# More places for staged keys and queries, half-size stages, padded rows and a new order in a two-layer attention kernel

## The diff under test

The places for staged data become a ring: three halves of keys (`KS`) and six groups of queries (`QS`), and the two DRAM buffers become two of each, for batches of even and odd number. The stages `pc`, `lgT`, `hid` and `eo` become words of half the size (a second half stays in the bank of the first), P6 becomes three words. The maxima and the ones move from rows 72 to 74 to rows 125 to 127, the rows between hold zeros, which POOL writes once with nine memsets (`zer`), and `tile` and `unit` now read 125 and 128 rows. `vtile` holds its heads nine columns apart instead of 32; the 32-column window of a head then covers columns of its neighbours, whose sums are not read. All lists of `ORDER` are written anew.

```diff
+VC = DH + 1
+VW = (NH - 1) * VC + QT
+KS, QS = 3, 6
+HH = NH // 2
+STEPS = {"pv": PV, "hid": 2, "eo": 2, "pc": 0, "lgT": 0}
-        vtile = sb("vtile", [P, 2, SC, NH, QT])
+        vtile = sb("vtile", [P, 2, SC, VW])
-        q_st = sb("q_st", [P, NH, T], BF16)
-        k_st = sb("k_st", [P, NH, S], BF16)
+        q_st = sb("q_st", [P, QS, GH, T], BF16)
+        k_st = sb("k_st", [P, KS, HH, S], BF16)
-        q_scr = nc.dram_tensor("q_scr", (NP, DH, NH, T), BF16, kind="Internal").ap()
-        k_scr = nc.dram_tensor("k_scr", (DH, NP, NH, S), BF16, kind="Internal").ap()
+        q_scr = nc.dram_tensor("q_scr", (2, NP, DH, NH, T), BF16, kind="Internal").ap()
+        k_scr = nc.dram_tensor("k_scr", (2, DH, NP, NH, S), BF16, kind="Internal").ap()
+        def k_place(b, half):
+            return (2 * b + half) % KS
+        def q_place(b, g):
+            return (NG * b + g) % QS
+        def k_user_before(b, half):
+            n = 2 * b + half - KS
+            return ("unit", n // 2, NH * (n % 2 + 1) - 1) if n >= 0 else None
+        def q_user_before(b, g):
+            n = NG * b + g - QS
+            return ("unit", n // NG, 2 * GH * (n % NG + 1) - 1) if n >= 0 else None
             def k_out(b, j):
-                if b > 0:
+                if b > 1:
                     for half in range(2):
-                        sp.wait_ge(s_kst[half], 16 * NP * b)
+                        sp.wait_ge(s_kst[b % 2][half], 16 * NP * (b // 2))
...
             def q_in(b, g):
                 heads = slice(g * GH, (g + 1) * GH)
-                if b > 0:
-                    sp.wait_ge(*of("unit", b - 1, 2 * GH * (g + 1) - 1))
+                if NG * b + g < QS:
+                    sp.wait_ge(*all_of("zer", range(2 * KS, 2 * KS + QS // 2)))
+                if q_user_before(b, g):
+                    sp.wait_ge(*of(*q_user_before(b, g)))
...
+            def ones():
+                sp.wait_ge(*of("vt0"))
+                sp.wait_ge(*all_of("zer", range(2 * KS)))
+                rows = NP * HH * S // T
+                sp.dma_start(k_st[P - NP:P, 0:2, :, :], onesb[0:2 * rows, :]).then_inc(s_ones, 16)
+                sp.dma_start(k_st[P - NP:P, 2:3, :, :], onesb[0:rows, :]).then_inc(s_ones, 16)
...
+            def unused_rows(i):
+                if i < 2 * KS:
+                    rows = k_st[:, i // 2, GH * (i % 2):GH * (i % 2 + 1), :].rearrange("p h t -> p (h t)")
+                else:
+                    q = 2 * (i - 2 * KS)
+                    rows = q_st[:, q:q + 2, :, :].rearrange("p q h t -> p (q h t)")
+                G.memset(rows.bitcast(F32), 0.0).then_inc(s["zer"], 1)
...
-            def hid_(b, k):
-                o = room("hid", b, k)
+            def hid_(b, z):
+                o = room("hid", b, z) if z % 2 == 0 else bank("hid", b, z - 1)
...
-                mm(o, q_st[0:KR, h, t * P:(t + 1) * P], k_st[0:KR, h, :]).then_inc(s["tile"], 1)
+                mm(o, q_st[0:P - NP, q_place(b, g), h % GH, t * P:(t + 1) * P],
+                   k_st[0:P - NP, k_place(b, h // HH), h % HH, :]).then_inc(s["tile"], 1)
...
-                    last = mm(o[:, j * T:(j + 1) * T], k_st[0:KR + NP, h, c * P:(c + 1) * P], q_st[0:KR + NP, h, :])
+                    last = mm(o[:, j * T:(j + 1) * T], k_st[:, k_place(b, h // HH), h % HH, c * P:(c + 1) * P],
+                              q_st[:, q_place(b, g), h % GH, :])
...
-                        last = mm(o[j * QT:(j + 1) * QT, 0:T], vtile[:, b % 2, c, g * GH + j, :],
+                        last = mm(o[j * QT:(j + 1) * QT, 0:T], vtile[:, b % 2, c, (g * GH + j) * VC:(g * GH + j) * VC + QT],
```

Of the new PE list, the beginning, one stretch in the middle and the end:

```diff
+        P1@6 P3@7 ctxT.0@3 P2@2 nxT.0@3 P5@0 P4@1 qm.0@2 P5g@6 s0.0.0@2 P6@5 s0.0.1@3 P6b P6c p0T.0.0@2 P5c@4 P5b@7
...
+        unit.0.31@5 tile.1.11@7 tile.1.12@2 pv.0.4@6 pv.0.5 tile.1.13@1 xqT.2@5 tile.1.14@2 tile.1.15@3 tile.1.16@4
+        tile.1.17@7 qproj.2@5 pc.3.0@0 tile.1.18@6 tile.1.19@5 pc.3.1 tile.1.20@7 tile.1.21@2 tile.1.22@3 lgT.3.0@1
+        hid.3.2@0 rows.1.1@5 lgT.3.1 tile.1.23@2 tile.1.24@5 tile.1.25@4 hid.3.3 tile.1.26@2 tile.1.27@7 pv.0.6@5
+        pv.0.7 tile.1.28@2 tile.1.29@4 tile.1.30@7 oT.0.1@1 tile.1.31@5 hid.3.4@6 hid.3.6@2 hid.3.5 rows.1.0@4
+        hid.3.0@7 tile.2.0@5 tile.2.1@3 hid.3.1 tile.2.2@2 tile.2.3@5 oT.0.0@4 rows.1.3@1 tile.2.4@6 tile.2.5@3
+        tile.2.6@0 unit.1.0@7 eo.3.2@1 unit.1.1@2 unit.1.2@5 eo.3.3 unit.1.3@4 unit.1.4@7 unit.1.5@0 unit.1.6@2
...
+        rows.3.3@6 unit.3.16@7 unit.3.17@1 unit.3.18@0 unit.3.19@4 unit.3.20@2 unit.3.21@3 unit.3.22@7 pv.3.2@5
+        unit.3.23@3 pv.3.3 unit.3.24@0 unit.3.25@2 unit.3.26@4 unit.3.27@6 unit.3.28@0 unit.3.29@7 unit.3.30@3
+        unit.3.31@6 pv.3.4@1 pv.3.5 pv.3.6@4 pv.3.7 onT.2@0 oT.3.0@7 oT.3.1@5 out.2@6 onT.3@1 out.3@5""",
```

More of the change, by code:

```diff
@@ L44 @@
     "pe": """
[L45 to L84, removed]
@@ new lines @@
+        eo.1.0@2 eo.1.2@1 eo.1.1 eo.1.3 kproj.1@6 s0.2.1@7 ctxT.3@0 p0T.2.0@5 qm.3@1 vproj.1@2 s0.3.0@6 hkvT.3@1
+        p0T.2.1@4 s0.3.1@3 kproj.2@0 tile.0.0@2 tile.0.1@5 tile.0.2@7 tile.0.3@6 xqT.1@4 tile.0.4@1 tile.0.5@2
+        tile.0.6@3 tile.0.7@0 pc.2.0@6 pc.2.1 qproj.1@7 tile.0.8@0 tile.0.9@4 tile.0.10@3 tile.0.11@2 hid.2.4@6
+        tile.0.12@7 tile.0.13@1 hid.2.0@5 kproj.3@7 tile.0.14@2 rows.0.0@3 hid.2.5 tile.0.15@7 tile.0.16@1 hid.2.1
+        tile.0.17@3 tile.0.18@2 lgT.2.0@1 hid.2.2@6 unit.0.0@2 unit.0.1@7 hid.2.3 unit.0.2@4 unit.0.3@2 unit.0.4@3
@@ new lines @@
+        lgT.2.1 unit.0.5@7 unit.0.6@0 tile.0.19@3 hid.2.6@5 unit.0.7@0 tile.0.20@2 rows.0.1@6 tile.0.21@1
+        tile.0.22@7 p0T.3.0@3 tile.0.23@0 tile.0.24@6 tile.0.25@2 tile.0.26@4 tile.0.27@7 tile.0.28@3 pv.0.0@0
+        pv.0.1 unit.0.8@7 unit.0.9@3 unit.0.10@5 unit.0.11@0 unit.0.12@6 unit.0.13@1 unit.0.14@7 eo.2.2@3
+        tile.0.29@7 tile.0.30@0 rows.0.2@4 tile.0.31@6 tile.1.0@2 tile.1.1@5 eo.2.3 unit.0.15@7 tile.1.2@4
+        tile.1.3@1 p0T.3.1@0 tile.1.4@6 eo.2.0@7 tile.1.5@1 unit.0.16@4 tile.1.6@2 eo.2.1 unit.0.17@0 unit.0.18@6
@@ new lines @@
+        tile.2.27@5 tile.2.28@2 tile.2.29@0 unit.2.3@7 unit.2.4@6 unit.2.5@4 unit.2.6@2 unit.2.7@3 tile.2.30@7
+        tile.2.31@0 out.0@4 rows.2.2@3 onT.1@5 vproj.2@1 unit.2.8@2 unit.2.9@6 unit.2.10@7 out.1@5 unit.2.11@3
+        unit.2.12@0 tile.3.0@1 rows.2.3@4 tile.3.1@2 tile.3.2@5 tile.3.3@7 tile.3.4@0 tile.3.5@4 tile.3.6@1
+        tile.3.7@3 tile.3.8@2 unit.2.13@6 pv.2.0@4 pv.2.1 unit.2.14@1 tile.3.9@6 tile.3.10@5 unit.2.15@7 tile.3.11@0
+        unit.2.16@4 unit.2.17@3 unit.2.18@1 unit.2.19@5 unit.2.20@7 unit.2.21@0 unit.2.22@4 unit.2.23@1 tile.3.12@2
@@ L144 @@
-        k_out.2.1 q_in.2.0 k_in.2.0 k_in.2.1 k_in.2.2 q_in.2.1 mrow.1.2 mrow.1.3 q_in.2.2 k_in.2.3 k_in.2.4 k_in.2.5
-        q_in.2.3 mrow.2.0 k_out.3.1 k_out.3.0 k_out.3.2 store.0 mrow.2.1 k_in.3.0 k_in.3.1 q_out.3.0 q_out.3.1
-        q_out.3.2 mrow.2.2 k_in.3.2 q_in.3.0 q_in.3.1 mrow.2.3 store.1 q_in.3.2 k_in.3.3 k_in.3.4 k_in.3.5 q_in.3.3
-        mrow.3.0 mrow.3.1 mrow.3.2 mrow.3.3 store.2 store.3""",
+        ones brows k_out.0.0 k_out.0.1 k_out.0.2 k_in.0.0 k_in.0.1 k_in.0.2 k_in.0.3 k_in.0.4 k_in.0.5 q_out.0.0
@@ L148 @@
+        q_out.3.2 mrow.2.1 q_in.3.0 q_in.3.1 q_in.3.2 mrow.2.2 mrow.2.3 store.0 store.1 q_in.3.3 k_in.3.3 k_in.3.4
+        k_in.3.5 mrow.3.0 mrow.3.1 mrow.3.2 mrow.3.3 store.2 store.3""",
 }
@@ L436, in _ @@
                 load_x(b)
-            sp.wait_ge(*of("vt0"))
-            sp.dma_start(k_st[KR:KR + NP, :, :], onesb[0:NP * NH * S // T, :]).then_inc(s_ones, 16)
-            tasks = dict(k_out=k_out, q_out=q_out, k_in=k_in, q_in=q_in, mrow=mrow, brows=brows, store=store)
+            tasks = dict(k_out=k_out, q_out=q_out, k_in=k_in, q_in=q_in, mrow=mrow, brows=brows, ones=ones, store=store)
             for kind, numbers, _ in tokens("sp"):
@@ L588, in values @@
                 act.wait_ge(*of("vproj", b))
[L589 removed]
+                A.copy(vtile[:, b % 2, :, 0:NH * VC].rearrange("p c (h d) -> p c h d", d=VC)[:, :, :, 0:DH],
+                       bank("vproj", b).rearrange("p (c h d) -> p c h d", c=SC, h=NH))\
                     .then_inc(s["vt"], 1)
@@ L721, in cond_columns, with cond_columns_too @@
                 pe.wait_ge(s_w1c, 16)
+                pe.wait_ge(*of("p4a"))
+                for z in range(4):
+                    last = mm(o[:, z * B:(z + 1) * B], w1[:, 2, z // RC, z % RC * P:(z % RC + 1) * P],
+                              cols[:, R_COND:R_COND + B])
+                last.then_inc(s["prep"], 1)
+            def cond_columns_too():
+                o = bank("P6")
                 pe.wait_ge(s_gw1, 32)
-                pe.wait_ge(*of("p4a"))
                 cond = cols[:, R_COND:R_COND + B]
-                for z in range(NZ):
+                for z in range(4, NZ):
                     lhsT = gw1[:, 2, :] if z == NZ - 1 else w1[:, 2, z // RC, z % RC * P:(z % RC + 1) * P]
```

296 lines of the change are left out of this document (162 added, 134 removed).

## The program it belongs to

```python
# layer 0: one attention over the raw context, three experts, a gate
nx       = layer_norm(x) * gamma + beta
evidence = softmax((nx @ Wq) @ (c @ Wk).T * 128**-0.5) @ (c @ Wv)
combined = concat([nx, evidence, broadcast(cond)])
probs    = softmax(combined @ router_W + router_b)               # 3 experts
h        = silu(combined @ e_w1 + e_b1)                          # 3 x 256
routed   = sum(probs * (h @ e_w2 + e_b2))
g        = sigmoid(silu(combined @ gate_w1 + gate_b1) @ gate_w2 + gate_b2)
x        = x + g * (routed @ out_w + out_b)
# layer 1: 16 heads of 8, scale and shift of both inputs from silu(cond)
q        = ada_ln(x, cond) @ Wq + bq
k, v     = split(ada_ln(c, cond) @ Wkv + bkv)
out      = softmax(q @ k.T / sqrt(8)) @ v                        # per head
x        = x + out @ Wp + bp
```

## Baseline

| what | us |
|---|---|
| median of three runs | 216.54 |
| the three runs | 212.78, 216.99, 216.54 |
| the execution that was profiled | 214.47 |
| its span, first to last instruction | 212.5 |
| outside the span (214.47 - 212.5) | 1.97 |

### Profiler output for the unedited kernel

The page is one execution under the profiler, slowest core; times in us unless marked ns, Lnnn a source line. Parts: engine busy times, 40 slices in busy tenths (PEclk is TensorE's granted clock), DMA queues, the critical chain, the costliest instruction groups (busy, mean ns, idle before and its releaser), DMA issues.

```text
span 212.5 us, 4379 instructions
## 1 busy us (share of the span) xinstructions
PE 199.9 (94%) x1538; PEld 136.1 (64%) x1538; DVE 157.5 (74%) x465; ACT 114.2 (54%) x251; POOL 44.4 (21%) x61
## 2 busy tenths in 40 slices
...
PEclk9975999999999999999999999999999999857995
...
GB/s 124 318 345 18 7 26 49 163 71 66 37 111 3 2 1 0 17 130 67 28 78 80 125 148 2 28 114 103 26 66 130 69 114 26 4 3 3 26 0 25
DMA packets 12148, 14.63 MB, mean 69 GB/s; under 512 B 1893, under 2 KB 9887, under 8 KB 11551
## 3 DMA queue, kind: packets, MB, share of 16 engines
...
q10 hardware_dynamic: 58, 0.01, 0.0%
...
## 4 chain that ended last, share of the span: by engine, by line
PE 68%; DVE 12%; ACT 9%; DMA 5%; issue 3%; SPq 1%; ACTq 0%; DVEq 0%
PE ps L665 61%; ACT probs L630 8%; DVE mx L1222 8%; PE ps L668 7%; DMA q_st<-q_scr 3%; DMA c_sb<-in_ctx 1%; DMA q_st<-mT 1%; DVE hT L1145 0%; DVE ve L1188 0%; ACT o_sb L637 0%; SPq L389 0%; DVE yacc L1152 0%; DVE mr L1241 0%; DVE mparts L1239 0%; DVE yacc L1157 0%
## 5 line engine op out<-in xcount | busy, mean ns | idle before, releaser
L1222 DVE TENSOR_REDUCE mx<-ps 128x1 f32<-128x512 f32 x128 | 80.9, 681 | 9.3 <-PE ps L665 9.0
L630 ACT ACTIVATE probs<-ps 128x512 f32<-128x512 f32 x128 | 65.6, 614 | 8.6 <-PE ps L665 8.2
L665 PE MATMUL ps<-q_st,k_st 75*128 75x256 bf16 x256 | 35.7, 283 | 1.3 <-ACT probs L630 0.5
L665 PE MATMUL ps<-k_st,q_st 72*128 72x512 bf16 x128 | 36.0, 389 | 0.4
L665 PE MATMUL ps<-probs,vtile 128*32 128x256 f32 x512 | 32.0, 397 | 0.6 <-ACT probs L630 0.4
L665 PEld LDWEIGHTS ps<-q_st,k_st 75*128 75x128 bf16 x256 | 23.5, 101 | 12.5 <-issue 3.4
L665 PEld LDWEIGHTS ps<-probs,vtile 128*32 128x32 f32 x512 | 16.1, 113 | 14.1 <-issue 2.9
L665 PEld LDWEIGHTS ps<-k_st,q_st 72*128 72x128 bf16 x128 | 11.9, 99 | 13.3 <-ACT probs L630 3.7
L601 ACT ACTIVATE tz<-ps 128x512 f32<-128x512 f32 (+1 forms) x16 | 8.7, 546 | 16.7 <-PE ps L665 16.6
L637 ACT COPY o_sb<-ps 128x256 f32<-128x256 f32 x16 | 6.2, 385 | 21.0 <-PE ps L665 20.8
L665 PE MATMUL ps<-nxT,w 128*128 128x256 f32 x48 | 14.3, 380 | 0.0
...
## 6 DMA issues: line engine op xcount, KB each, us to landing
...
```

The lines of the kernel that those rows point to most:

```text
L630: A.activation(probs[:, g % 2, j, half * 2 * T:(half + 1) * 2 * T], bank("unit", b, u), ACT.Exp)\
L665: return nc.tensor.matmul(out, lhsT, rhs, start=start, stop=stop)
L1222: V.tensor_reduce(mx[:, b, t, h:h + 1], bank("tile", b, i), AX_X, ALU.max, negate=True)\
```

## A guess before measuring

PE was taken as the busy engine (199.9 of 212.5 us), with loss at half clock. 212.5 - 3.3 - 1.7 - 0.6 + 0.3 + 0.3 = 207.5 us of span, with 1.97 outside 209.5; range 203.5 to 217.

## On the chip

Run time went down by 4.3%.

The kernel after takes 205.5 us (median of four runs, 203.88 to 205.93); the kernel before took 216.08 us (four runs, 212.78 to 216.99). The ratio is 0.9565, with a 95% interval of 0.9458 to 0.9671: faster, by 10.6 us in the medians where 7.0 were forecast. The profiled execution took 205.5 us, its span 203.7.

What follows compares the result with a forecast made beforehand.

Steps and rivals of the forecast that it cites:

- Padded rows: Tiles and units on 125/128 rows keep TensorE's clock full from 184.1 to 194.4 us: -3.3 us, bounds 0 and -3.6.
- Order anew: All lists reordered, tiles moved ahead: 0 us, as PE has little idle time; bounds -2.9 and +6.7.
- bound of -2.9: Most the new order could gain: PE's idle time between 64.2 and 184.1 us.
- Halves: pc, lgT, hid, eo in twice the words: nothing by itself; lets short words stand between.
- P6 in three words: Splitting the 28 small matmuls halves the loss of the early half clock (to 20.3 us): -1.7 us.
- Staging: Staging in a ring removes SP's waits for the last unit and the read-back: -0.6 us, bounds 0 and -2.9.
- Memsets: Nine zero-writing memsets on POOL may hold up DVE before the first tile: +0.3 us, bounds 0 and 7.9.
- Packed vtile and pv: Packed vtile: nothing, same matmul columns and rows. pv: fewer joined pairs and one torn apart, +0.3 us.
- the sign that no wait of PE would name it: Sign of being right: no PE wait that names q_st or k_st.
- the first (the padding does not hold the clock): Rival: the late half clock among tiles and units stays, 212.8 us; chance 0.17.
- The second (tiles too far ahead): Rival: 28 tiles without a unit before unit.1.0 fill DVE and idle PE, 221.3 us; chance 0.13.
- The third (the order does more, 204.9): Rival: the early clock fall goes altogether and the middle's idle time is used, 204.9 us; chance 0.20.

Runs made afterwards that it cites:

- o_pad: The kernel after with the old order of its lists, rows kept at 125/128: 211.43 us, ratio 0.9816 to the kernel before.
- o_tight: The kernel after with the old order and tiles and units on 72/75 rows again: 217.1 us, ratio 1.009 to the kernel before.
- a_tight: The kernel after, new order kept, with tiles and units on 72/75 rows again: 205.56 us, ratio 0.9555 to the kernel before.
- a_zer2: The kernel after with each of POOL's nine memsets done twice: 205.65 us, ratio 0.9556 to the kernel before.
- a_gap_bare: a_gap with 72/75 rows and without the nine memsets and the waits for them: 202.53 us, ratio 0.9419 to the kernel before.
- a_gap: The kernel after with P5c, P5b and ctxT.2 moved between s0.0.1, P6b and P6c: 202.61 us, ratio 0.9564 to the kernel before.
- a_mxhalf: The kernel after with each row maximum taken over half of the columns: 205.23 us, ratio 0.9528 to the kernel before.

## Review

### Why the prediction was right, and where it was not

The direction and most of the size came true (205.5 against 209.5, inside the range), but not for the reasons with the largest terms. A term of -3.3 was 0, one of 0 was the largest, and that the sum still fell into the range is in part luck.

*Padded rows, -3.3.* As a statement on the old order it holds: o_pad against o_tight is 136.8 - 133.2 = 3.6 us in the middle of the profiles, with ACT (busy 14.83 of 15.5 us in the last batch of o_pad) the limit that was named, and 5.7 in the medians. As a term of this change it is 0. The step that failed is to give the late clock to one part when another part of the change, the order, holds it as well (clock 0.981 to 0.992 in a_tight without padding). The rule of the Trainium skill weighed there ("TensorE: Matmul & The Clock Gate", "Part 1: The HAM clock gate") speaks of how busy PE was; o_pad and o_tight differ in rows alone, and their clocks differ, so here the measurement decides. One reading of the rows was loose: the `pv` behind which the clock came back begin at 190.31, and the clock stayed at half for 4.1 us of them (190.3 to 194.4).

*Order anew, 0.* The largest miss: -5.9 us at padded rows (211.43 to 205.5; 5.8 against a_zer2 on the same chip), -11.5 without (217.1 to 205.56). The bound of -2.9 was PE's idle time in the windows, and it was no bound. At full clock the old order idles for 4.7 us. Of the 8.1 us between the middles of o_pad and after, idle time explains 4.7 - 1.2 = 3.5, and 2.3 are words moved over its ends (the first tile 1.9 us later, the tail 0.4 longer). The last 2.3 are in time shown as busy, where waits can hide; that was not followed further.

*Halves, nothing by itself.* True of o_tight, where they stand side by side. In this new order they carry 4.7 us. The sentence that they let short words stand between was there, without a price.

*P6 in three words, -1.7.* The early half clock did shrink from 6.8 to 3.4 us in the profile after the earlier trace rows, which looks like a hit. It cannot count as one: equal lists show either length.

*Staging, -0.6.* Not seen: PE still waits 0.6 us, now for `k_st`, so the sign that no wait of PE would name it failed as well. With the old order no gain shows (o_tight). The new order needs the ring, since tile.2.0 stands ahead of unit.1.0, and before no key of batch 2 was staged until unit.1.15 had read its place; that follows from the lists, and the ring was not taken out by itself.

*Memsets, +0.3.* No larger cost shows (205.65 with twice as many, and a_gap_bare without any is as fast as a_gap), but one sign was wrong: there was a PE wait behind them, 0.75 us. The rule of the Trainium skill that VectorE, in certain modes, and GpSimd exclude each other for a whole instruction ("SBUF — State Buffer", "SBUF: two separate sides") agrees with the trace: 1.89 us for `p` beside them, 0.49 alone. That `p` waited for a whole row of them, and not for one, is more than the rule says.

*Packed vtile and pv* were not tried alone.

Of the rivals, the first (the padding does not hold the clock) is refuted for the old order and without object in the new. The second (tiles too far ahead) did not come: DVE was full and PE stayed busy, and a_mxhalf shows why it cost nothing. The third (the order does more, 204.9) came nearest, but in part by other means than it named: PE's idle time shrank to 1.2 us, and the early fall stayed. One sign of being wrong came up, a first tile later than 66 us (66.3): more words stand ahead of it, and a_gap has it at 64.4.
